# Forty row tiles in place of 32 in an embedding-interaction tower, with 32 row sums turned by identity products

## The edit

The column tiles fall from 92 to 84 and the row tiles rise from 32 to 40 (groups of four, `SUM_BY`). The row sums of the first two groups, 32 columns, go to a new zeroed tensor `z_extra_sb` and are added into the last column bank by four products with the identity; the other 128 are transposed as before. The spread of the sums over the engines, the place of tiles, transposes and layer parts, and `LATE` are set anew. The rings of products grow from 6 and 4 to 7 and 5 slots; for that, `rows` shrinks to three slots (the gather of a later block waits for an earlier block's transposes), and `h2`, `y` and `dense_sb` lie in other tensors.

```diff
 SUM_BY = {
-    (9, 0): ["act", "dve", "act", "act"],
+    (8, 0): ["act", "act", "act", "act"],
+    (10, 0): ["act", "act", "act", "act"],
     (11, 0): ["act", "act", "act", "act"],
-    (12, 1): ["act", "act", "pool", "act"],
-    (13, 0): ["pool", "act", "act", "pool"],
-    (13, 1): ["pool", "act", "act", "pool"],
-    (14, 0): ["act", "pool", "act", "pool"],
-    (14, 1): ["act", "act", "pool", "act"],
-    (15, 1): ["act", "pool", "act", "pool"],
+    (12, 0): ["act", "pool", "act", "pool"],
+    (13, 0): ["act", "pool", "act", "pool"],
+    (13, 1): ["dve", "dve", "act", "pool"],
+    (14, 0): ["act", "act", "pool", "act"],
+    (14, 1): ["pool", "pool", "act", "pool"],
+    (15, 0): ["act", "pool", "dve", "pool"],
+    (15, 1): ["pool", "act", "pool", "dve"],
 }
+EXTRA = 2
-PAD = {9: 3, 10: 1, 11: 2, 12: 2, 13: 2, 15: 5}
+PAD = {8: 2, 10: 5, 11: 2, 12: 2, 14: 4, 15: 5}
-C_SLOTS = 6
-R_SLOTS = 4
+C_SLOTS = 7
+R_SLOTS = 5
-ID_KEPT, ID_OTHERS = KEPT[1], OTHERS[-2:]
+ID_KEPT, ID_OTHERS = KEPT[1], OTHERS[1:3]
+ROW_SLOTS = 3
-LATE = 3
+LATE = 4
-TURNED_BEFORE = {7: 2, 8: 3, 9: 3, 10: 4, 11: 2, 12: 6, 13: 5, 14: 3, 15: 5}
+TURNED_BEFORE = {7: 2, 8: 2, 9: 2, 10: 4, 11: 5, 12: 6, 13: 5, 14: 6, 15: 4}
-PARTS_AT = [87, 95, 105, 112]
+PARTS_AT = [92, 96, 112, 116]
...
+        z_extra_sb = sb("z_extra_sb", [P, BT, P])
...
                 if k == ID_KEPT.start or k in ID_OTHERS:
                     pool.wait_ge(hot_one_done, 2 * HC * (2 if k in ID_KEPT else 3))
+                if k in OTHERS[ROW_SLOTS:]:
+                    pool.wait_ge(turned, OTHERS[OTHERS.index(k) - ROW_SLOTS] - HOT_BLOCKS + 1)
...
+            nc.vector.memset(z_extra_sb[:], 0.0).then_inc(extra_zero, 1)
...
+                        pe.wait_ge(rows_summed["act"], EXTRA * BT)
+                        for t in range(BT):
+                            nc.tensor.matmul(z_ps[:, t * P:(t + 1) * P], z_extra_sb[:, t, :], ident_sb,
+                                             start=False, stop=False)
```

More of the change, by code:

```diff
@@ L113, with sum_column @@
 BANK_UNITS = P // 2
-assert 2 * NU + DENSE == COLUMN_BANKS * P
-assert len(SUM_BY) * 2 * KEPT_FIELDS == P
+EXTRA_SUMS = EXTRA * 2 * KEPT_FIELDS
+assert 2 * NU + DENSE + EXTRA_SUMS == COLUMN_BANKS * P
+assert len(SUM_BY) * 2 * KEPT_FIELDS == P + EXTRA_SUMS
+EXTRA_ROW = GROUP - (DENSE + EXTRA_SUMS) // GROUPS
+def sum_column(n):
+    if n < EXTRA_SUMS:
+        per_group = EXTRA_SUMS // GROUPS
+        return GROUP * (n // per_group) + EXTRA_ROW + n % per_group
+    return n - EXTRA_SUMS
 BURST, BEHIND = 4, 1
@@ L193, in tower @@
         idx = sb("idx", [P, BT, F], i32)
-        rows = sb("rows", [P, len(OTHERS), BT, 2, D])
+        rows = sb("rows", [P, ROW_SLOTS, BT, 2, D])
         kept = sb("kept", [P, len(KEPT), BT, KEPT_FIELDS, D])
         z_rows_sb = sb("z_rows_sb", [P, BT, P])
+        z_extra_sb = sb("z_extra_sb", [P, BT, P])
         consts_sb = sb("consts_sb", [P, P + 2 * GROUP + HC])
         dense_sel_sb = sb("dense_sel_sb", [DENSE, GROUPS, GROUP])
-        dense_sb = sb("dense_sb", [DENSE, B])
         e_pair = sb("e_pair", [P, NK, B])
@@ L205, in tower @@
         z = sb("z", [P, BANKS, B])
+        dense_sb = z[0:DENSE, BANKS - 1, :]
         w1_sb = sb("w1_sb", [P, 4, H1])
@@ L211, in tower @@
         h1 = sb("h1", [P, H1 // P, B])
-        h2 = sb("h2", [P, H2 // P, B])
-        y = sb("y", [P, P])
+        h2, y = column_prod[:, 0, :, :], column_prod[:, 1, 0, 0:P]
         ident_sb, ones_sb = consts_sb[:, 0:P], consts_sb[:, P:P + 2 * GROUP]
         hot_row_sb = consts_sb[:, P + 2 * GROUP:]
-        hot_tables_sb = [h1[:, 0:2, :], h1[:, 2:4, :], h2[:]]
+        hot_tables_sb = [h1[:, 0:2, :], h1[:, 2:4, :], h2]
         hot_id = [kept[:, 1, t, :, :].rearrange("p r d -> p (r d)").bitcast(i32) for t in range(BT)]
@@ L240, in tower @@
         y_zero = sem("y_zero")
+        extra_zero = sem("extra_zero")
         hot_one_done = sem("hot_one_done")
@@ L274, in gathered_rows, with row_sums @@
                     return kept[:, n, t, 2 * (k - blocks.start):2 * (k - blocks.start) + 2, :]
-            return rows[:, OTHERS.index(k), t, :, :]
+            return rows[:, OTHERS.index(k) % ROW_SLOTS, t, :, :]
+        def row_sums(k, n, t):
+            first = sum_column(Z_AT[k, n])
+            return z_rows_sb[:, t, first:first + 2 * KEPT_FIELDS]
         def product(m):
@@ L315, in _ @@
             sp.dma_start(dense_sel_sb[:], dense_sel).then_inc(dense_in, 16)
-            sp.dma_start(dense_sb[:], dense_t).then_inc(dense_in, 16)
+            sp.dma_start(dense_sb, dense_t).then_inc(dense_in, 16)
             for n in range(2, len(CHUNKS) - 1):
@@ L353, in _ @@
                         pool.wait_ge(pool_added, halves)
-                    sums = z_rows_sb[:, t, Z_AT[k, n]:Z_AT[k, n] + 2 * KEPT_FIELDS]
-                    nc.gpsimd.tensor_tensor(sums, made[:, :, 0], made[:, :, 1],
+                    nc.gpsimd.tensor_tensor(row_sums(k, n, t), made[:, :, 0], made[:, :, 1],
                                             ALU.add).then_inc(rows_summed["pool"], 1)
@@ L384, in sum_rows @@
                 k, (_, n, t) = TILES[m]
+                if Z_AT[k, n] < EXTRA_SUMS:
+                    act.wait_ge(extra_zero, 1)
                 act.wait_ge(prod_done, m + 1)
@@ L388, in sum_rows @@
                         z_at = Z_AT[k, n] + side * KEPT_FIELDS + r
+                        sums = z_extra_sb if z_at < EXTRA_SUMS else z_rows_sb
+                        z_at = sum_column(z_at)
                         mine = product(m)[:, side, r * D:(r + 1) * D]
                         last = nc.scalar.activation(mine, mine, ACT.Identity,
-                                                    accum_out=z_rows_sb[:, t, z_at:z_at + 1])
+                                                    accum_out=sums[:, t, z_at:z_at + 1])
                 last.then_inc(rows_summed["act"], 1)
@@ L457, in _ @@
                         dve.wait_ge(prod_done, m + 1)
-                        nc.vector.tensor_reduce(z_rows_sb[:, t, Z_AT[k, n]:Z_AT[k, n] + 2 * KEPT_FIELDS],
+                        nc.vector.tensor_reduce(row_sums(k, n, t),
                                                 made.rearrange("p s (r d) -> p (s r) d", d=D),
@@ L558, in sum_units @@
                             nc.tensor.matmul(z_ps[GROUP * q:GROUP * (q + 1), :], dense_sel_sb[:, q, :],
-                                             dense_sb[:], start=True, stop=False)
+                                             dense_sb, start=True, stop=False)
+                        pe.wait_ge(rows_summed["act"], EXTRA * BT)
+                        for t in range(BT):
+                            nc.tensor.matmul(z_ps[:, t * P:(t + 1) * P], z_extra_sb[:, t, :], ident_sb,
+                                             start=False, stop=False)
                     last_row = u + GROUPS >= min(BANK_UNITS * (bank + 1), NU)
@@ L661, in z_rows @@
                 pair = sorted((order[2 * KEPT[n].start + i], order[2 * k + side]))
-                at[COLUMN_BANKS * P + first + side * KEPT_FIELDS + i] = pair_index(*pair)
+                z_at = first + side * KEPT_FIELDS + i
+                bank = COLUMN_BANKS - 1 if z_at < EXTRA_SUMS else COLUMN_BANKS
+                at[bank * P + sum_column(z_at)] = pair_index(*pair)
     at[at < 0] = F * (F - 1) // 2 + np.arange(DENSE)
```

## The program it belongs to

```python
e = jnp.stack([tbl_f[ids[:, f]] for f in range(32)], axis=1)   # 512 x 32 x 64
row, col = np.triu_indices(32, k=1)
z = jnp.einsum('bni,oni,bno->bn', e[:, row], kernel, e[:, col])  # 512 x 496
h = jnp.concatenate([z, dense_ctx], axis=1)                    # 512 x 512
h = jnp.maximum(h @ W_top1 + b_top1, 0.0)
h = jnp.maximum(h @ W_top2 + b_top2, 0.0)
y = h @ W_top3
```

## Baseline

| | before |
|---|---|
| median of 3 runs | 226.14 us (225.86 to 226.48) |
| the profiled execution's own time | 226.65 us |
| its span | 224.8 us |
| TensorE busy | 212.2 us (94%) |
| VectorE busy | 168.4 us (75%) |
| ScalarE busy | 118.4 us (53%) |
| GpSimd busy | 133.6 us (59%) |
| granted TensorE clock | 1.00 |

### One profiled run, no edit

How to read it: one execution, slowest core, us unless ns; L and a number is a source line. 1 busy time by engine, 2 the same in 40 slices (tenths; PEclk the granted TensorE clock), 3 DMA queues, 4 the chain that set the end, 5 groups by cost and what they waited for, 6 DMA issues and landing times.

```text
span 224.8 us, 3498 instructions
## 1 busy us (share of the span) xinstructions
PE 212.2 (94%) x1088; PEld 80.8 (36%) x1088; DVE 168.4 (75%) x186; ACT 118.4 (53%) x729; POOL 133.6 (59%) x168
## 2 busy tenths in 40 slices
PE   0699989799999999999999999999999999999994
PEld 0355533234333333333433324323333433324341
DVE  0789918778777788998878998968788976895220
ACT  2001533221050006695159999993999899951232
POOL 0878777777777777777777778156666443430000
DMA  6999999211111111111121111000000000000000
GB/s 161 384 375 388 393 383 354 59 31 23 32 23 29 26 29 23 31 26 29 23 32 25 29 25 25 0 3 0 1 3 0 1 0 0 4 0 0 0 0 0
DMA packets 8937, 16.71 MB, mean 74 GB/s; under 512 B 2612, under 2 KB 3400, under 8 KB 8920
## 3 DMA queue, kind: packets, MB, share of 16 engines
q1 hardware_dynamic: 5304, 12.93, 16.1%
q0 software_dynamic: 3328, 3.41, 7.7%
q10 hardware_dynamic: 288, 0.17, 0.3%
HBM read 16.50 MB, written 0.00 MB: 73 GB/s over the span
## 4 chain that ended last, share of the span: by engine, by line
PE 80%; POOL 11%; DMA 4%; issue 3%; ACT 0%
PE u_ps L541 34%; PE z_ps L561 19%; PE u_ps L535 13%; POOL kept L337 7%; POOL rows L337 4%; PE t_ps L574 3%; PE u_ps L625 3%; PE t_ps L508 3%; DMA kept<-in_tbl,idx 2%; DMA idx<-in_ids 2%; PE u_ps L588 2%; PE u_ps L620 2%; PE z_ps L558 0%; ACT h L422 0%; PE t_ps L583 0%
## 5 line engine op out<-in xcount | busy, mean ns | idle before, releaser
L470 DVE TENSOR_TENSOR column_prod<-u_ps,e_pair 128x1024 f32<-128x1024 f32 x80 | 94.3, 1217 | 15.5 <-PE u_ps L541 15.5
L541 PE MATMUL u_ps<-e_pair,w 64*128 64x512 f32 x368 | 89.4, 605 | 0.0
L390 ACT ACTIVATE row_prod<-row_prod 128x64 f32<-128x64 f32 x336 | 80.3, 241 | 4.5 <-DVE row_prod L455 4.5
L337 POOL DMA_INDIRECT kept<-in_tbl,idx x64 | 62.0, 968 | 19.5 <-issue 19.5
L390 ACT ACTIVATION_READ_ACCUMULATOR row_prod<-row_prod 128x1 f32 x336 | 63.0, 188 | 0.0
L541 PEld LDWEIGHTS u_ps<-e_pair,w 64*128 64x128 f32 x368 | 32.9, 186 | 50.9 <-issue 28.6
L337 POOL DMA_INDIRECT rows<-in_tbl,idx x40 | 39.1, 976 | 17.0 <-issue 11.9
L350 POOL TENSOR_TENSOR row_prod<-row_prod 128x512 f32<-128x512 f32 (+4 forms) x50 | 30.2, 605 | 27.8 <-DVE row_prod L455 24.6
L455 DVE TENSOR_TENSOR row_prod<-u_ps,kept 128x1024 f32<-128x1024 f32 x32 | 38.5, 1217 | 9.3 <-PE u_ps L535 6.5
L561 PE MATMUL z_ps<-column_prod,consts_sb 128*32 128x512 f32 x368 | 44.7, 599 | 0.0
L371 ACT COPY e_pair<-t_ps 128x512 f32<-128x512 f32 x14 | 8.2, 582 | 56.4 <-PE t_ps L508 52.4
(11 more groups left out here) (40 smaller groups left out, 93.1 us busy)
## 6 DMA issues: line engine op xcount, KB each, us to landing
w<-in_kp SPq DMA_DIRECT2D x14, 512.0 KB, 15.3
h<-in_hot SPq DMA_DIRECT2D x3, 512.0 KB, 6.8
kept<-in_hot_ids SPq DMA_DIRECT2D x4, 256.0 KB, 6.0
kept<-in_tbl,idx POOLq DMA_INDIRECT x64, 2.5
w_sb<-in_w SPq DMA_DIRECT2D x1, 1024.0 KB
w<-in_kp SPq DMA_DIRECT2D x3, 256.0 KB, 12.6
rows<-in_tbl,idx POOLq DMA_INDIRECT x40, 2.4
rows<-in_hot_ids SPq DMA_DIRECT2D x2, 256.0 KB, 7.3
```

The costliest lines, as they stand in the source:

```text
L337: nc.gpsimd.indirect_dma_start(out=gathered_rows(k, t)[:, c % 2, :], out_offset=None, in_=tables[order[c]], in_offset=bass.IndirectOffsetO ...
L390: last = nc.scalar.activation(mine, mine, ACT.Identity, accum_out=z_rows_sb[:, t, z_at:z_at + 1])
L470: nc.vector.tensor_tensor(made, have, e_pair[:, j:j + 1, :].broadcast_to([P, 2, B]), ALU.mult).then_inc(prod_done, 1)
L541: last = nc.tensor.matmul(u_ps[:, m % U_SLOTS, side, :], w[own, at, :], e_pair[own, c // 2, :], start=True, stop=True)
```

## A guess before measuring

TensorE's list was taken to bound the kernel from 60 us on: -3.9 + 0.4 + 0.9 = -2.6 us, with 0.6 us given back by VectorE-bound stretches. So 226.1 - 2.6 + 0.6 = 224.1 us, range 222.7 to 225.9.

## On the chip

About level: a run takes 0.21% less time than it did.

The changed kernel took 225.68 us (median of 22 runs, 225.0 to 226.69) against 226.21 us for the kernel before (22 runs): a ratio of 0.9979, 95% interval 0.9969 to 0.9989. It is 0.53 us faster (0.2%), where 2.0 us were forecast.

A forecast was written before the change was run, and what follows sets the result against it.

The forecast's parts named there:

- TensorE's list sets the end from 60 us on: From 60 us TensorE never stands idle, so work taken off its list comes off the end if VectorE keeps up.
- Sixteen fewer ones-products are worth 3.9 us: Eight column tiles removed from TensorE's list take 16 units of ones-products with them, 0.243 us each: -3.9 us.
- A row tile costs TensorE more than a column tile, +0.4 us for eight: First products of eight row tiles replace those of eight column tiles on TensorE, 1.02 against 0.97 us a tile: +0.4 us.
- Identity products 0.9 us: Four added identity products on TensorE stream as much as one 512-column product over all 128 rows: +0.9 us.
- VectorE gives back 0.6 us, because block 13 and the start of block 15 turn VectorE-bound: VectorE needs 18.3 against TensorE's 17.9 us in block 13, 17.0 against 15.9 in block 15's first twelve tiles: +0.6 us net.
- ScalarE's added sums come early, where it was idle, and cost nothing: ScalarE gets two more tiles of 16 sums, but earlier, where it was idle; no term in the sum.
- the way to a loss: Blocks 10 and 11: ScalarE's copies queue behind eight row tiles, TensorE waits; with VectorE's stretches 227.3 us; slower: chance 0.10.
- GpSimd's last gather waits for block 12's transposes, which come first anyway: GpSimd's last gather now waits for block 12's turn, which should come first anyway; no term in the sum.

## Looking back

### Why the prediction was off

**The main cause of the outcome.** The change took 2.4 us of work off TensorE's list, as forecast within 0.2 us, but 1.84 us came back as waits of TensorE, up to 1.48 us of it for ScalarE. These are distances from the start of one piece of TensorE's list to the start of the next, between the transposes of block 5 and that of the row sums, where TensorE's list sets the time. ScalarE works through its list in order. It was in the sums of two row tiles of block 8, 3.8 us each, when the transposes of block 9 came, and TensorE lost 1.18 us waiting for ScalarE's copy of them. With ScalarE's order alone changed, so that the copy stands ahead of the second of these sums (and two later copies ahead of a sum), the list became 1.14 us shorter in the trace, and the kernel took 224.83 us, where the changed kernel took 225.59 us in the same series. At block 15 TensorE lost another 0.30 us beside a late copy; this is read from the trace, and no run changed the order there.

Point by point:

- *TensorE's list sets the end from 60 us on.* It held. With the four identity products left out, which take 1.09 us, the list was 1.10 us shorter and the time fell to 224.67 us.
- *Sixteen fewer ones-products are worth 3.9 us.* It was 3.72 us: four groups of 0.857 us and two bursts fewer of 0.14 us each. The 0.243 us per unit came from busy times, which overlap a little at the edges.
- *A row tile costs TensorE more than a column tile, +0.4 us for eight.* It does not; both take 0.857 us from start to start. 1.02 and 0.97 us were busy time per tile, with the edges in it. The new order has one run of tiles more, which cost 0.20 us.
- *Identity products 0.9 us.* It was 1.09 us.
- *VectorE gives back 0.6 us, because block 13 and the start of block 15 turn VectorE-bound.* It was about 0.35 us: 0.92 us of TensorE's waits put down to VectorE before, 1.27 us after. That the size came near is in part luck, as the working behind it does not hold. It counted 1.94 us of TensorE for a column tile, where its own rows give 0.97 + 0.49 = 1.46 us, left out the transposes, identity products and layer parts that lie in these blocks, and took 1.22 us for a product that VectorE starts every 1.13 us. Its added row sums cost nothing: with them left out, every row of the account of TensorE's list stayed within 0.05 us. The cost arises where five or more tiles follow each other on TensorE's list with nothing between them: `u_ps` has three slots, and a product every 1.13 us meets a tile every 0.857 us. (In the kernel before, eight tiles with only transposes between them cost 0.28 of the 0.92 us; that is read from its trace.) Block 13 lost 0.44 us so, the start of block 15 nothing beyond the 0.30 us named above, and five runs of five tiles elsewhere 0.15 to 0.17 us each. With half of VectorE's row products left out, these waits vanished.
- *ScalarE's added sums come early, where it was idle, and cost nothing.* This is the step that failed: the wait for ScalarE was put at nothing and was 1.18 us at block 9, with up to 0.30 us more at block 15. Engines with much idle time still answer late if a long job is ahead in their list. Block 8 had no row sums before; its four tiles now bring 15.3 us of them, and two of the four stood ahead of block 9's copy. The prediction named this mechanism as the way to a loss, but put it at blocks 10 and 11, where it counted ScalarE as fullest, and at 0.1 of chance; no start of a block there shows a wait above 0.04 us. It struck at block 9, where only one tile of TensorE's lay between the transposes and the first tile that needs the copy. The new place of these transposes has a part in it: two tiles ahead of the block instead of three, which by the kernel's lists puts the copy behind the second sum and not ahead of it. No run put that back alone.
- *GpSimd's last gather waits for block 12's transposes, which come first anyway.* It held: its gathers show no wait for TensorE.

The sum by what was measured: -3.72 + 1.09 + 0.20 + 1.48 + 0.35 = -0.60 us, beside -0.53 us in the timed runs. The 1.48 us count all of block 15's 0.30 us as ScalarE's. VectorE's pace alone cost other runs of that length 0.16 us, so an estimate of what ScalarE's order cost by itself is 1.3 to 1.5 us. The measured 225.68 us lies inside the stated range, near its upper end, but the forecast had no term that takes it there.

Two sentences of the Trainium skill bear on this. "Perfetto Trace Analysis", section Identifying the Most-Contended Engine, says that matmul busy share is not a good measure of how close TensorE is to its limit, because pipelined instructions look smaller in the trace. It is a poor measure here too, but it errs the other way: the stretch from 140 to 180 us shows 40.00 of 40 us busy while a run of six tiles in it lost 0.44 us. "FP8 and Floating Point Precision", section TensorE Precision Notes, says that true FP32 takes four passes through the array. At the granted clock of 1.00 (the 2.4 GHz level), and if a pass takes a column in each cycle, an estimate from it is 4 x 512 / 2.4 = 853 ns for 512 columns; the trace agrees with 0.857 us for a pair of such products side by side.

### What to carry to other kernels

When work moves to an engine that is mostly idle, look not at its share but at what its list holds behind the new work: a 0.6 us copy that feeds the busiest engine belongs ahead of a 3.8 us sum. (Cutting the sum into pieces with the copy between them might do as well; no run here shows it.) To price a change on a full TensorE, use the distance from start to start of its pieces instead of busy time; it gives what a piece really costs, and it shows waits that the busy time covers. When bursts are taken out between tiles, look at how many tiles then follow each other, as a slower engine behind them catches up mainly in the bursts; that fewer bursts made the difference here is argued from the trace and was not tested by itself.

### What the runs showed of the hardware

Beyond 0.857 us for each tile (two products of 512 columns, each on half of the rows) or group of four ones-products, TensorE took 0.20 us once in every run of tiles and 0.14 us once in every burst, whatever its length. The four identity products of 128 columns took 1.09 us in all, 0.23 us more than the 0.86 us of one product of 512 columns over all 128 rows (four took 3.44 us from start to start, L656); they start right behind the dense products, so no wait for ScalarE is in it. VectorE's product of 1024 columns has a record of 1.22 us, but a new one begins every 1.13 us (four in a row, at 144.89, 146.03 and 148.29 us with one between the last two). ScalarE sums 64 columns in 0.24 us from start to start, the read of its accumulator (0.19 us) included.
